# Two residual adapter layers in float32: the low parts of the background chunks move from VectorE to GpSimd

## The chip, the cores and the metric

The kernel runs on one core of one Trainium2 chip. The time is the device time of one execution in microseconds, the median of several runs. TensorE multiplies; ScalarE, VectorE and GpSimd work element by element; SyncE's queue (SPq in the profile) issues every transfer between HBM and SBUF.

## What is computed

Eight samples of 512 tokens with 2048 features pass two layers. Layer 0 adds a low-rank term of rank 16; layer 1 adds a full 2048 x 2048 product, a bias and another low-rank term, each with adapters chosen by the sample:

```python
def _L0_cond_ref(x, A, B, adapter_ids):
    Bx = jnp.einsum('bni,bri->bnr', x, B[adapter_ids])
    return jnp.einsum('bnr,bor->bno', Bx, A[adapter_ids]) * 1.0

def _L1_cond_ref(x, adapter_mapping, W, b, lora_As, lora_Bs):
    base_out = jnp.einsum('bti,oi->bto', x, W) + b
    lora_h = jnp.einsum('bti,bir->btr', x, lora_As[adapter_mapping])
    return base_out + jnp.einsum('btr,bro->bto', lora_h, lora_Bs[adapter_mapping]) * 2.0

x = x + _L0_cond_ref(x, L0_cond_A, L0_cond_B, itok_B_4_50)
x = x + _L1_cond_ref(x, itok_B_0_23, L1_cond_W, L1_cond_b, L1_cond_lora_As, L1_cond_lora_Bs)
```

## The kernel before

Every float32 operand of a large product is split in two: a high part (type fp32r) that ScalarE makes by a copy, and a low part, the operand minus its high part, made on VectorE. TensorE then makes three products for one: high by high, high by low, low by high (lines 495 to 497).

Two samples are handled together in a group, so there are four groups. The large product of a group is cut into seven products of 1024 x 1024 blocks (sums of blocks of W by sums of blocks of x, listed in the table `W_BLOCKS`), and each product into eight steps of 128 output features: 7 x 8 x 4 = 224 steps. A step is 24 matmuls of 128 x 128 by 128 x 512. `where(s)` gives the group g, the product i and the output block o of step s.

Beside the 224 steps lie 96 **background chunks**, numbered z, each a tile of 128 x 1024 (`background(s)` says which chunks TensorE takes in step s). The first 32 are chunks of W for the *images* (W applied to the layer-0 adapters, six matmuls a chunk, lines 447 to 449), two in each of the steps 1 to 16. The other 64 are chunks of x for the *down-projections* (four matmuls a chunk, lines 465 and 466): two in each of the steps 19 to 22, one in each of the steps 24 to 31, and sixteen in each later group, at o = 0, 2, 4, 5 of its products 0 to 3. In a step TensorE takes its first chunk after six matmuls and its second after eighteen.

A chunk goes this way. SyncE loads it into one of two buffers `bg_raw` (line 315; half of the x chunks are read from the tile `resident` and need no load). It waits for that until the low part of the chunk two loads back is done (`bg_ready`). ScalarE makes `bg_hi` (line 557) once the chunk has landed and TensorE has used chunk z - 2 (`bg_used`). Then comes `bg_lo` (line 657), and TensorE may start. There are two buffers each of `bg_raw`, `bg_hi` and `bg_lo`.

Each engine's instructions run in the order in which they are written. VectorE's turn for step s is: add the finished step s - 1 out of PSUM (`add`), the low part of the next weights (`split_w`, line 630), in some steps a sum and a low part of x (`sum_x` line 646, `split_x` line 652), the sum of two W blocks (`sum_w`, line 626, first group only), the low parts of the next step's background chunks, and `complete` (line 693). SyncE's queue is in order too: while it waits for `bg_ready`, the stores of W sums, the loads of W and x behind it and the copies of adapter rows (`load_rows`, lines 372 and 374, with a register load from line 343 before each) stand.

GpSimd does nothing in this kernel but four memsets of constants at the start.

Of the kernel before, what the change touches and what calls it, by code (L numbers as in the profile page):

```python
# [8 lines left out]
ALU = mybir.AluOpType  # L9
# [23 lines left out]
STEPS = GROUPS * PER_GROUP  # L33
# [20 lines left out]
def where(s):  # L54
    g, rest = divmod(s, PER_GROUP)
    return (g, *divmod(rest, H))
# [7 lines left out]
def background(s):  # L64

    if s >= STEPS:
        return []
    g, i, o = where(s)
    if g:
        places = (0, 2, 4, 5)  # L70
        return [IMAGE + 16 * g + 4 * i + places.index(o)] if i < 4 and o in places else []
    if 1 <= s <= 16:
        return [2 * s - 2, 2 * s - 1]
    if 19 <= s <= 22:
        return [IMAGE + 2 * (s - 19), IMAGE + 2 * (s - 19) + 1]
    return [IMAGE + 8 + s - 24] if 24 <= s <= 31 else []


def chunk(z):

    return (None, z) if z < IMAGE else (turn((z - IMAGE) // 8), (z - IMAGE) % 8)


def streamed(z):

    n, k = chunk(z)
    return n is None or (k < 4) == (n % 2 == 1)
# [47 lines left out]
def build(nc, x, ids0, ids1, a0, a0_down, b0, w, w_rows, bias, a1, b1, mask, w_sums, images, out):  # L135
    with ExitStack() as ctx:
        def sb(name, shape, dt, stack=ctx):
            return stack.enter_context(nc.sbuf_tensor(name, shape, dt))
# [4 lines left out]
        def sem(name):  # L143
            return ctx.enter_context(nc.semaphore(name))
# [8 lines left out]
        bg_hi = [sb(f"bg_hi{k}", [P, 2, T], F32R) for k in range(2)]  # L153
        bg_lo = [sb(f"bg_lo{k}", [P, 2, T], F32R) for k in range(2)]
# [67 lines left out]
        bg_hi_ready = sem("bg_hi_ready")  # L222
        bg_ready = sem("bg_ready")
# [13 lines left out]
        block = ctx.enter_context(nc.Block())  # L237

        def f32(ap):
            return ap.bitcast(F32)  # L240
# [11 lines left out]
        def bg_source(z):  # L252
            n, k = chunk(z)
            if streamed(z):
                return bg_raw[STREAM[z] % 2][:, :, :]
            return resident[n % 2][:, 2 * (k % 4):2 * (k % 4) + 2, :]
# [263 lines left out]
        def _(act):  # L520
# [10 lines left out]
            def split_x(p, r):  # L531
                i, q = p % PRODUCTS, CH * p + r
                if i in STAGED:
                    act.wait_ge(x_summed, staged_number(p, r) + 1)
                else:
                    act.wait_ge(resident_loaded[1 if i == 3 else 0][r], DMA * (p // PRODUCTS + 1))
                if q >= X_PARTS:
                    before, part = divmod(q - X_PARTS, CH)
                    if part < 2:
                        act.wait_ge(x_used, 2 * before + part + 1)  # L540
                    else:
                        act.wait_ge(step_done, H * (before + 1))
                if q in (4, 5):

                    act.wait_ge(across_done, 1)
                    act.wait_ge(a0_ready, 1)
                act.activation(x_hi[q % X_PARTS][:, :, :], x_source(p, r), ACT.Copy).then_inc(x_hi_ready, 1)  # L547
# [49 lines left out]
            for s in range(STEPS):  # L597
# [16 lines left out]
                if o == X_SPLIT_AT[2] and p + 1 < PRODUCTS * GROUPS:  # L614
                    split_x(p + 1, 2)
                    split_x(p + 1, 3)

        @block.vector
        def _(dve):
            def sum_w(s):  # L620
# [7 lines left out]
            def split_w(s):  # L628
                dve.wait_ge(w_hi_ready, s + 1)
                dve.tensor_tensor(w_lo[s % W_PARTS][:, :, :], w_one[s % W_ONES][:, :, :],  # L630
                                  f32(w_hi[s % W_PARTS][:, :, :]), ALU.subtract).then_inc(w_ready, 1)

            def sum_x(p, r):
                g, i = divmod(p, PRODUCTS)
                if i not in STAGED:
                    return
                stage, cs = x_stage[r % 2][:, :, :], slice(2 * r, 2 * r + 2)
                if i == 0:
                    for k in range(2):
                        dve.wait_ge(resident_loaded[k][r], DMA * (g + 1))  # L640
                    if CH * p + r >= 2:
                        dve.wait_ge(x_ready, last_staged(p, r) + 1)
                    dve.tensor_tensor(stage, resident[0][:, cs, :], resident[1][:, cs, :], ALU.add).then_inc(x_summed, 1)
                    return
                dve.wait_ge(x_loaded[r % 2], DMA * (loads_in_slot(p, r) + 1))
                dve.tensor_tensor(stage, stage, resident[1 if i in (2, 6) else 0][:, cs, :],  # L646
                                  ALU.subtract if i in (1, 6) else ALU.add).then_inc(x_summed, 1)

            def split_x(p, r):
# [1 line left out]
                dve.wait_ge(x_hi_ready, q + 1)  # L651
                dve.tensor_tensor(x_lo[q % X_PARTS][:, :, :], x_source(p, r),  # L652
                                  f32(x_hi[q % X_PARTS][:, :, :]), ALU.subtract).then_inc(x_ready, 1)

            def split_bg(z):
                dve.wait_ge(bg_hi_ready, z + 1)
                dve.tensor_tensor(bg_lo[z % 2][:, :, :], bg_source(z), f32(bg_hi[z % 2][:, :, :]), ALU.subtract)\  # L657
                   .then_inc(bg_ready, 1)

            def add(s):  # L660

                g, i, o = where(s)
                ps = acc[s % BANKS][:, :]
                a0, b1, mid = (t[:, o, :] for t in sums)
                if i != 6:
                    dve.wait_ge(step_done, s + 1)
                if i == 0:
                    if g:

                        dve.wait_ge(out_stored[o], DMA * 4 * g)  # L670
                    dve.tensor_tensor(a0, ps, resident[0][:, o, :], ALU.add)  # L671
                    dve.tensor_tensor(b1, ps, resident[1][:, o, :], ALU.add).then_inc(bank_free, 1)
                if i == 1:
                    dve.tensor_tensor(b1, b1, ps, ALU.add).then_inc(bank_free, 1)  # L674
                if i == 2:
                    dve.wait_ge(sum_loaded[o], DMA * (2 * g + 1))
                    dve.tensor_tensor(mid, mid, ps, ALU.add)  # L677
                    dve.tensor_tensor(b1, b1, ps, ALU.subtract).then_inc(bank_free, 1)
                if i == 3:
                    dve.tensor_tensor(a0, a0, ps, ALU.add).then_inc(first_added, 1)  # L680
                if i == 4:
                    dve.wait_ge(sum_loaded[o], DMA * (2 * g + 2))
                    dve.tensor_tensor(mid, mid, ps, ALU.add).then_inc(first_added, 1)
                if i == 5:
                    dve.tensor_tensor(a0, a0, ps, ALU.subtract).then_inc(first_added, 1)
# [44 lines left out]
            for s in range(STEPS):  # L730
                g, i, o = where(s)
                p = PRODUCTS * g + i
                if s >= 1:
                    add(s - 1)
                if s + 1 < STEPS:
                    split_w(s + 1)
                if p + 1 < PRODUCTS * GROUPS:
                    if o in X_SUM_AT:
                        sum_x(p + 1, X_SUM_AT.index(o))
                    if o in X_SPLIT_AT[:2]:  # L740
                        split_x(p + 1, X_SPLIT_AT.index(o))
                if s - 1 in LAST:
                    add_down(LAST[s - 1])
                sum_w(s + 2)
                for z in background(s + 1):
                    split_bg(z)
                if s >= 1:
                    complete(s - 1)
                if s == 1:
                    dve.wait_ge(across_done, 1)  # L750
                    dve.wait_ge(mask_loaded, DMA)
                    dve.tensor_tensor(across[:, :], down_ps[:, 0:P], mask_sb[:, :], ALU.mult).then_inc(across_ready, 1)
                if s - 1 in IMAGE_LAST:
                    j = IMAGE_LAST[s - 1]
                    dve.wait_ge(image_done, j + 1)
                    dve.wait_ge(rows_loaded, 2 * NB * DMA * (j // 2 + 1))
                    if j:
                        dve.wait_ge(image_stored, DMA * j)
                    dve.tensor_tensor(image[:, :], image_ps[j % 2][:, :], a0_rows[:, T * (j % 2):T * (j % 2 + 1)],
                                      ALU.add).then_inc(image_ready, 1)  # L760
                if s - 1 in LAST:
                    split_rank_x(LAST[s - 1])
                if s + 1 in FIRST:
                    split_down(FIRST[s + 1])
                if (i, o) in RANK_SPLIT:
                    split_rank(g, RANK_SPLIT[i, o])
                if o == X_SPLIT_AT[2] and p + 1 < PRODUCTS * GROUPS:
                    split_x(p + 1, 2)
                    split_x(p + 1, 3)
# [38 lines left out]
```

## Time and profile before

| | |
|---|---|
| median of 3 runs | 1461.14 us (1460.78 to 1465.53) |
| the profiled execution | 1460.86 us, its span 1459.1 us |
| TensorE busy | 1405.0 us, 96% of the span |
| VectorE busy | 940.4 us, 64% |
| ScalarE busy | 485.7 us, 33% |
| GpSimd busy | 0.2 us |
| mean granted TensorE clock | 0.987 |

The rows further down come from one profiled execution. Times are from the start of the span. PE is the matmuls of TensorE, PEld its weight loads, DVE VectorE, ACT ScalarE, POOL GpSimd, SPq the transfer queue. A row of a timeline gives the start, the length, the engine, the line and the tiles, output before the arrow; in brackets the idle time ahead of it and what ended it. An x2 merges two neighbours.

### The profile page before, as it was taken

To read this page: it belongs to the slowest core of one execution; us is meant where nothing else is said; L and a number is where in the kernel's file an instruction comes from. 1 tells how busy PE (TensorE), PEld (TensorE's weight loads), DVE (VectorE), ACT (ScalarE), POOL (GpSimd) and SP (SyncE) were. 2 spreads that over 40 slices of the span, in tenths; PEclk is the share of its full clock that TensorE was granted. 3 is DMA by queue.
4 is the path that set the end of the run, shared out by engine and by line. 5 is a ranking of instruction groups with operands and counts; after the bars stand their busy time and mean duration, and the time that the engine had idled before them with its cause. 6 is when DMAs were issued, how large, how long until landed. Compare 5 with 4: busy or idle time off the path is not lost.

```text
span 1459.1 us, 15911 instructions
## 1 busy us (share of the span) xinstructions
PE 1405.0 (96%) x5992; PEld 1132.3 (78%) x5992; DVE 940.4 (64%) x991; ACT 485.7 (33%) x491; POOL 0.2 (0%) x4
## 2 busy tenths in 40 slices
PE   3699699999999999999999999999999999999999
PEld 2477478788888888888888888888888888888887
DVE  4587367878676665666656766566666666656662
ACT  3234244433223343333233334332323333332231
POOL 0000000000000000000000000000000000000000
PEclk9799799999999999999999999999999999999999
DMA  8799666899897444456856444457765444357642
GB/s 300 256 334 341 221 222 225 289 363 344 257 355 264 130 143 142 162 188 203 259 199 203 144 135 154 142 181 234 240 208 196 145 154 141 133 177 241 187 164 80
DMA packets 104112, 308.37 MB, mean 211 GB/s; under 512 B 13284, under 2 KB 17508, under 8 KB 104036
## 3 DMA queue, kind: packets, MB, share of 16 engines
q1 hardware_dynamic: 104036, 307.36, 63.1%
q8 instruction: 48, 0.79, 0.2%
q14 instruction: 28, 0.23, 0.1%
HBM read 251.73 MB, written 55.57 MB: 211 GB/s over the span
## 4 chain that ended last, share of the span: by engine, by line
PE 91%; SPq 4%; DVE 2%; issue 1%; DMA 1%; ACT 0%; ACTq 0%
PE acc L495 27%; PE acc L497 27%; PE acc L496 27%; PE acc L479 2%; PE down_ps L465 2%; PE down_ps L466 2%; SPq L343 1%; DMA bg_raw<-w_rows 1%; PE image_ps L447 1%; PE image_ps L448 1%; PE image_ps L449 1%; DVE bg_lo L657 1%; SPq L374 0%; SPq L372 0%; DVE w_one L626 0%
## 5 line engine op out<-in xcount | busy, mean ns | idle before, releaser
L495 PE MATMUL acc<-x_hi,w_hi 128*128 128x512 f32 x1792 | 713.1, 398 | 31.7 <-DVE x_lo L652 17.2
L497 PE MATMUL acc<-x_hi,w_lo 128*128 128x512 f32 x1792 | 709.6, 396 | 0.0
L496 PE MATMUL acc<-x_lo,w_hi 128*128 128x512 f32 x1792 | 709.1, 396 | 0.0
L529 ACT ACTIVATE w_hi<-w_one 128x1024 fp32r<-128x1024 f32 x224 | 237.5, 1060 | 707.2 <-PE acc L497 658.8
L495 PEld LDWEIGHTS acc<-x_hi,w_hi 128*128 128x128 f32 x1792 | 339.2, 189 | 114.5 <-issue 15.2
L496 PEld LDWEIGHTS acc<-x_lo,w_hi 128*128 128x128 f32 x1792 | 338.9, 189 | 80.5 <-issue 1.2
L497 PEld LDWEIGHTS acc<-x_hi,w_lo 128*128 128x128 f32 x1792 | 338.5, 189 | 80.3
L630 DVE TENSOR_TENSOR w_lo<-w_one,w_hi 128x1024 fp32r<-128x1024 f32 x224 | 273.6, 1222 | 110.6 <-ACT w_hi L529 95.8
L652 DVE TENSOR_TENSOR x_lo<-x_stage,x_hi 128x1024 fp32r<-128x1024 f32 x80 | 96.1, 1221 | 46.1 <-ACT x_hi L547 46.1
L693 DVE SCALAR_TENSOR_TENSOR sums<-acc,bias_sb,sums 128x512 f32<-128x512 f32 x128 | 95.6, 747 | 44.8 <-PE acc L479 44.6
L547 ACT ACTIVATE x_hi<-x_stage 128x1024 fp32r<-128x1024 f32 x80 | 83.4, 1056 | 111.3 <-DVE x_stage L646 82.6
L657 DVE TENSOR_TENSOR bg_lo<-bg_raw,bg_hi 128x1024 fp32r<-128x1024 f32 x64 | 77.7, 1221 | 33.7 <-ACT bg_hi L557 33.4
L557 ACT ACTIVATE bg_hi<-bg_raw 128x1024 fp32r<-128x1024 f32 x64 | 67.2, 1054 | 88.7 <-DMA bg_raw<-w_rows 59.1
L646 DVE TENSOR_TENSOR x_stage<-x_stage,resident 128x1024 f32<-128x1024 f32 x64 | 78.0, 1218 | 3.2 <-DMA x_stage<-x 3.2
L677 DVE TENSOR_TENSOR sums<-sums,acc 128x512 f32<-128x512 f32 x32 | 21.9, 686 | 69.4 <-PE acc L497 69.4
L626 DVE TENSOR_TENSOR w_one<-w_one,w_two 128x1024 f32<-128x1024 f32 x40 | 48.7, 1218 | 23.1 <-DMA w_two<-w 23.1
L465 PE MATMUL down_ps<-bg_hi,down 128*128 128x512 f32 x128 | 50.6, 396 | 0.5 <-DVE bg_lo L657 0.5
L479 PE MATMUL acc<-rank_x,rank_w 96*128 96x512 f32 x128 | 51.0, 398 | 0.0
L466 PE MATMUL down_ps<-bg_lo,down 128*128 128x512 f32 x128 | 50.4, 393 | 0.0
L680 DVE TENSOR_TENSOR sums<-sums,acc 128x512 f32<-128x512 f32 x32 | 22.0, 686 | 41.0 <-PE acc L497 41.0
L674 DVE TENSOR_TENSOR sums<-sums,acc 128x512 f32<-128x512 f32 x32 | 21.9, 684 | 35.4 <-PE acc L497 35.3
L671 DVE TENSOR_TENSOR sums<-acc,resident 128x512 f32<-128x512 f32 x32 | 22.0, 687 | 33.3 <-PE acc L497 33.3
(44 smaller groups left out, 543.4 us busy)
## 6 DMA issues: line engine op xcount, KB each, us to landing
w_one<-w_sums SPq DMA_DIRECT2D x120, 512.0 KB, 3.3
w_one<-w SPq DMA_DIRECT2D x104, 512.0 KB, 5.2
x_stage<-x SPq DMA_DIRECT2D x64, 512.0 KB, 4.5
out<-sums SPq DMA_DIRECT2D x128, 256.0 KB, 4.4
w_two<-w SPq DMA_DIRECT2D x40, 512.0 KB, 8.0
w_sums<-w_one SPq DMA_DIRECT2D x40, 512.0 KB, 6.5
resident<-x SPq DMA_DIRECT2D x32, 512.0 KB, 6.3
bg_raw<-w_rows SPq DMA_DIRECT2D x32, 512.0 KB, 5.7
```

The source lines that it names most:

```text
L465: pe.matmul(down_ps[:, :], weights, hi[:, u, :], start=(c == 0), stop=False)
L466: mm = pe.matmul(down_ps[:, :], weights, lo[:, u, :], start=False, stop=(c == C - 1))
L479: pe.matmul(acc[s % BANKS][:, :], rank_w[:, P * o:P * (o + 1)], rank_x[side][:, :], start=False, stop=True, skip_group_check=True).then_in ...
L495: pe.matmul(ps[:, :], w_hi[ws][:, c, :], hi, start=(c == 0), stop=False)
L496: pe.matmul(ps[:, :], w_hi[ws][:, c, :], lo, start=False, stop=False)
L497: mm = pe.matmul(ps[:, :], w_lo[ws][:, c, :], hi, start=False, stop=(c == H - 1))
L529: act.activation(w_hi[s % W_PARTS][:, :, :], w_one[s % W_ONES][:, :, :], ACT.Copy).then_inc(w_hi_ready, 1)
L547: act.activation(x_hi[q % X_PARTS][:, :, :], x_source(p, r), ACT.Copy).then_inc(x_hi_ready, 1)
L630: dve.tensor_tensor(w_lo[s % W_PARTS][:, :, :], w_one[s % W_ONES][:, :, :], f32(w_hi[s % W_PARTS][:, :, :]), ALU.subtract).then_inc(w_read ...
L652: dve.tensor_tensor(x_lo[q % X_PARTS][:, :, :], x_source(p, r), f32(x_hi[q % X_PARTS][:, :, :]), ALU.subtract).then_inc(x_ready, 1)
L657: dve.tensor_tensor(bg_lo[z % 2][:, :, :], bg_source(z), f32(bg_hi[z % 2][:, :, :]), ALU.subtract)\
L693: dve.scalar_tensor_tensor(out=tile, in0=acc[s % BANKS][:, :], scalar=bias_sb[:, f:f + 1], in1=tile, op0=ALU.add, op1=ALU.add).then_inc(ba ...
```

## The change

GpSimd gets an instruction stream of its own: for every chunk, in order, it waits for `bg_hi_ready`, subtracts, and raises `bg_ready`. The same subtraction leaves VectorE's stream. Tiles, shapes, types, semaphores and their counts stay; the streams of TensorE, ScalarE and SyncE are the same instruction by instruction. Code below the new block has moved down by a few lines.

```diff
+        @block.gpsimd
+        def _(pool):
+            for s in range(STEPS):
+                for z in background(s):
+                    pool.wait_ge(bg_hi_ready, z + 1)
+                    pool.tensor_tensor(bg_lo[z % 2][:, :, :], bg_source(z), f32(bg_hi[z % 2][:, :, :]), ALU.subtract)\
+                        .then_inc(bg_ready, 1)
+
         @block.vector
         def _(dve):
...
-            def split_bg(z):
-                dve.wait_ge(bg_hi_ready, z + 1)
-                dve.tensor_tensor(bg_lo[z % 2][:, :, :], bg_source(z), f32(bg_hi[z % 2][:, :, :]), ALU.subtract)\
-                   .then_inc(bg_ready, 1)
...
                 sum_w(s + 2)
-                for z in background(s + 1):
-                    split_bg(z)
                 if s >= 1:
                     complete(s - 1)
```

VectorE's turn for step 10, before (131.6 to 140.2 us of the trace), up to the first row of the next turn; a digit at a name is the number of its buffer:

```order
L674 TENSOR_TENSOR sums1<-sums1,acc3 128x512
L630 TENSOR_TENSOR w_lo1<-w_one1,w_hi1 128x1024
L646 TENSOR_TENSOR x_stage1<-x_stage1,resident1 128x1024
L652 TENSOR_TENSOR x_lo3<-x_stage1,x_hi3 128x1024
L626 TENSOR_TENSOR w_one2<-w_one2,w_two0 128x1024
L657 TENSOR_TENSOR bg_lo0<-bg_raw0,bg_hi0 128x1024
L657 TENSOR_TENSOR bg_lo1<-bg_raw1,bg_hi1 128x1024
L674 TENSOR_TENSOR sums1<-sums1,acc0 128x512
```

And the same turn with the change:

```order
L677 TENSOR_TENSOR sums1<-sums1,acc3 128x512
L638 TENSOR_TENSOR w_lo1<-w_one1,w_hi1 128x1024
L654 TENSOR_TENSOR x_stage1<-x_stage1,resident1 128x1024
L660 TENSOR_TENSOR x_lo3<-x_stage1,x_hi3 128x1024
L634 TENSOR_TENSOR w_one2<-w_one2,w_two0 128x1024
L677 TENSOR_TENSOR sums1<-sums1,acc0 128x512
```

The two `bg_lo` rows are gone from it, and nothing else has moved. GpSimd's whole stream behind its four memsets, with the change:

```order
L618 UNCONDITIONAL_BRANCH
L623 ISA
L623 TENSOR_TENSOR bg_lo<-bg_raw,bg_hi 128x1024 x36
L623 TENSOR_TENSOR bg_lo<-resident,bg_hi 128x1024 x8
L623 TENSOR_TENSOR bg_lo<-bg_raw,bg_hi 128x1024 x8
...
L623 TENSOR_TENSOR bg_lo<-bg_raw,bg_hi 128x1024 x4
```

All 96 stand there, in the order of z. At the edge from product 2 to product 3 of the first group (steps 24 and 25, 251.6 to 263 us) VectorE's stream before reads:

```order
L705 TENSOR_TENSOR rank_sum<-down_ps,rank_sum 32x512
L626 TENSOR_TENSOR w_one1<-w_one1,w_two1 128x1024
L657 TENSOR_TENSOR bg_lo0<-resident0,bg_hi0 128x1024
L709 TENSOR_TENSOR rank_x1<-rank_sum,rank_x1 32x512
...
L652 TENSOR_TENSOR x_lo3<-resident1,x_hi3 128x1024
...
L630 TENSOR_TENSOR w_lo1<-w_one1,w_hi1 128x1024
L626 TENSOR_TENSOR w_one2<-w_one2,w_two0 128x1024
L657 TENSOR_TENSOR bg_lo1<-resident0,bg_hi1 128x1024
```

With the change:

```order
L708 TENSOR_TENSOR rank_sum<-down_ps,rank_sum 32x512
L634 TENSOR_TENSOR w_one1<-w_one1,w_two1 128x1024
L712 TENSOR_TENSOR rank_x1<-rank_sum,rank_x1 32x512
...
L660 TENSOR_TENSOR x_lo3<-resident1,x_hi3 128x1024
...
L638 TENSOR_TENSOR w_lo1<-w_one1,w_hi1 128x1024
L634 TENSOR_TENSOR w_one2<-w_one2,w_two0 128x1024
```

One `bg_lo` no longer stands ahead of the `x_lo` rows, and one no longer stands last behind `w_one`.

## Rows read from the trace of the kernel before

**Rows 1.** Busy time, TensorE clock, DMA share in four stretches of the span

```profile
core 0: us, PE busy (x) PEld busy (x) DVE busy (x) ACT busy (x) POOL busy (x), PEclk, DMA share, GB/s
50.00:150.00 100.00, 99.18 (x415) 78.94 (x414) 79.62 (x81) 40.19 (x39) 0.00 (x0) 0.98 0.91 325
150.00:174.00 24.00, 10.91 (x33) 7.47 (x32) 6.09 (x6) 3.82 (x4) 0.00 (x0) 0.71 0.68 214
250.00:300.00 50.00, 48.95 (x209) 38.69 (x208) 43.17 (x46) 21.76 (x26) 0.00 (x0) 1.00 0.85 296
400.00:1450.00 1050.00, 1050.00 (x4512) 849.73 (x4512) 665.63 (x711) 345.19 (x352) 0.00 (x0) 1.00 0.56 184
```

**Rows 2.** Waits in 150 to 200 us: total, times, longest

```profile
PE image_ps L447 <- DVE bg_lo L657: 5.6, 1, 5.6
```

**Rows 3.** VectorE by line, 50 to 150 us: busy us, mean ns | idle before

```profile
L657 DVE TENSOR_TENSOR bg_lo<-bg_raw,bg_hi 128x1024 fp32r<-128x1024 f32 x24 | 29.0, 1222 | 15.0 <-ACT bg_hi L557 14.8
L626 DVE TENSOR_TENSOR w_one<-w_one,w_two 128x1024 f32<-128x1024 f32 x12 | 14.6, 1219 | 0.8 <-DMA w_two<-w 0.8
L630 DVE TENSOR_TENSOR w_lo<-w_one,w_hi 128x1024 fp32r<-128x1024 f32 x12 | 14.6, 1216 | 0.0
L646 DVE TENSOR_TENSOR x_stage<-x_stage,resident 128x1024 f32<-128x1024 f32 x5 | 6.1, 1218 | 1.2 <-DMA x_stage<-x 1.2
L652 DVE TENSOR_TENSOR x_lo<-x_stage,x_hi 128x1024 fp32r<-128x1024 f32 x5 | 6.0, 1222 | 3.4 <-ACT x_hi L547 3.4
```

**Rows 4.** Chain of work in time order, 136 to 174 us: start, length, what

```profile
138.00 2.28 DVE bg_lo L657 x2
140.30 0.33 SPq L315
...
161.85 9.15 DMA bg_raw<-w_rows
...
172.11 1.24 DVE bg_lo L657
173.39 0.80 PE image_ps L447
```

**Rows 5.** ScalarE (one row) and VectorE, 127 to 138 us: start, length, line

```profile
137.12 1.06 ACT L557 ACTIVATE bg_hi<-bg_raw 128x1024 fp32r<-128x1024 f32 x1 [0.54 <-DMA bg_raw<-w_rows]
...
127.95 1.23 DVE L657 TENSOR_TENSOR bg_lo<-bg_raw,bg_hi 128x1024 fp32r<-128x1024 f32 x1 [2.29 <-ACT bg_hi L557]
129.83 1.23 DVE L657 TENSOR_TENSOR bg_lo<-bg_raw,bg_hi 128x1024 fp32r<-128x1024 f32 x1 [0.65 <-ACT bg_hi L557]
```

**Rows 6.** VectorE and ScalarE by line, whole span: larger tile, one-input pass

```profile
L557 ACT ACTIVATE bg_hi<-bg_raw 128x1024 fp32r<-128x1024 f32 x64 | 67.2, 1054 | 88.7 <-DMA bg_raw<-w_rows 59.1 <-PE image_ps L449 18.6 <-DMA bg_raw<-x 11.0
...
L727 DVE TENSOR_TENSOR a_lo<-a_raw,a_hi 128x2048 fp32r<-128x2048 f32 x1 | 2.3, 2293 | 5.8 <-ACT a_hi L595 5.8
```

**Rows 7.** Group edge, 253 to 265 us: VectorE, ScalarE, TensorE

```profile
253.32 1.21 DVE L657 TENSOR_TENSOR bg_lo<-resident,bg_hi 128x1024 fp32r<-128x1024 f32 x1
...
258.01 1.04 ACT L557 ACTIVATE bg_hi<-resident 128x1024 fp32r<-128x1024 f32 x1
...
264.33 0.50 PE L465 MATMUL down_ps<-bg_hi,down 128*128 128x512 f32 x1 [0.55 <-DVE bg_lo L657]
```

**Rows 8.** A late background chunk, 479 to 483 us: ScalarE, VectorE, TensorE

```profile
479.02 1.05 ACT L557 ACTIVATE bg_hi<-bg_raw 128x1024 fp32r<-128x1024 f32 x1
...
479.14 1.23 DVE L652 TENSOR_TENSOR x_lo<-x_stage,x_hi 128x1024 fp32r<-128x1024 f32 x1 [1.12 <-ACT x_hi L547]
480.29 1.22 DVE L657 TENSOR_TENSOR bg_lo<-bg_raw,bg_hi 128x1024 fp32r<-128x1024 f32 x1
...
482.15 0.39 PE L465 MATMUL down_ps<-bg_hi,down 128*128 128x512 f32 x1
```

**Rows 9.** A usual background chunk, 507 to 512 us: VectorE, TensorE

```profile
507.47 1.22 DVE L657 TENSOR_TENSOR bg_lo<-resident,bg_hi 128x1024 fp32r<-128x1024 f32 x1
...
511.98 0.39 PE L465 MATMUL down_ps<-bg_hi,down 128*128 128x512 f32 x1
```

## The prediction, written before the changed kernel ran

> **What bounds the kernel now.** Read the stretches first [rows 1]. From 400 to 1450 us TensorE is busy for 1050.00 of 1050 us at full clock, while VectorE is busy for 665.63. No work taken off VectorE can shorten that stretch; it can only be lengthened. From 50 to 150 us, where the image chunks run, TensorE is busy 99.18 of 100 us, VectorE 79.62, the transfers 0.91: everything is nearly full. From 150 to 174 us TensorE stands for 24 - 10.91 = 13.1 us. Around 250 to 300 us it loses 1.05 us. What lies before 50 us (first loads) is not touched: GpSimd would finish chunks 0 and 1 early there, but TensorE takes them in step 1, which starts on weights and transfers.
>
> Second, the chain of 136 to 174 us [rows 4]. It begins with the two low parts on VectorE at 138.0 us, which release SyncE (line 315). From 140.3 to 161.85 us SyncE issues one adapter row after another, then the load of chunk 24 takes 9.15 us, then come `bg_hi`, `bg_lo` at 172.11 and TensorE at 173.39. TensorE waited 5.6 us for that last `bg_lo` [rows 2]. So this chain sets when TensorE goes on, and two `bg_lo` places lie on it: the pair at its head and the one at its end. It also means that small losses of TensorE before 150 us cost nothing by themselves, as it stands afterwards anyway; they cost only what they delay the head of the chain.
>
> Third, the distance between a low part and its first matmul in the saturated stretch. A usual chunk has `bg_lo` from 507.47 to 508.69 and its matmul at 511.98: 3.3 us to spare [rows 9]. Six chunks are late: those at o = 5 of products 0 and 1 in groups 1 to 3, where ScalarE first makes an `x_hi` of the same turn. There `bg_lo` ends at 481.51 and TensorE comes at 482.15: 0.64 us to spare [rows 8].
>
> **What the change removes.** 96 low parts of 1.22 us, 117 us of VectorE. By rows 1 that is worth nothing in the saturated stretch. It can help only where VectorE's queue makes TensorE wait, which is the group edge: chunk 41 has its high part at 258.01 + 1.04 = 259.05, but VectorE reaches its low part so late that TensorE stands 0.55 us at 264.33 [rows 7]. All of the 1.05 us of that stretch goes: -1.0 us.
>
> **What it adds.** 96 GpSimd subtractions of 128 x 1024 with two inputs. No row of this trace has one, so I bound it. VectorE does it in 1.22 us, reading both inputs at once: the lower end. An engine that takes the two inputs and the output one after the other needs three such passes, 3.7 us: the upper end. The nearest rows in between are two one-input passes of ScalarE, 2 x 1.05 = 2.1 us, and VectorE's tile of twice the size, 2.29 us [rows 6]. I take 2.3 us, half of VectorE's rate.
>
> The Trainium skill, GPSIMD Engine Reference, section "Performance versus the Vector engine", has a 2048-element float32 `tensor_tensor` at 4497 ns on GpSimd and 2293 ns on VectorE. This trace agrees on the second to the nanosecond, and has nothing on the first; the estimate for 1024 elements by that page is 2.25 us, which would change the sum below by under half a microsecond.
>
> Now the places, without any disturbance between the two engines.
> (a) End of the chain: 2.3 in place of 1.24 us [rows 4], +1.1 us.
> (b) Head of the chain. Chunk 19 had its low part from 129.83 to 131.05, directly behind chunk 18's at 127.95 [rows 5]. On GpSimd chunk 18 ends at 130.2 and chunk 19 at 132.5, 1.5 us later. Its end releases the load of chunk 21, on which ScalarE waited at 137.12 [rows 5]. So `bg_hi` of 21 ends at 137.12 + 1.5 + 1.06 = 139.7, its low part at 142.0, where it ended at 140.28: +1.7 us for all that SyncE issues behind it. (With an unmoved load it would be two low parts from 136.6 on, 141.2: +0.9.)
> (c) The group edge: -1.0 us, as above.
> (d) The six late chunks: high part ready at 480.07, low part on GpSimd until 482.4, needed at 482.15: 0.25 us each, +1.5 us. The usual chunk, one of 42, ends 1.1 us later and keeps 2.2 of its 3.3 us [rows 9].
> Sum: 1.1 + 1.7 - 1.0 + 1.5 = +3.3 us.
>
> **Do the two engines hold each other up?** Both read SBUF, and in this kernel GpSimd was idle, so no row shows it. The bounds are none and full exclusion (while one subtracts two SBUF tiles, the other waits). Full exclusion, in rows: from 50 to 150 us VectorE's other two-input work from SBUF is 14.6 + 14.6 + 6.1 + 6.0 = 41.3 us, and GpSimd needs 24 x 2.3 = 55.2 us [rows 3]. That is 96.5 us out of 100 on one shared resource. VectorE's remaining 79.6 - 29.0 - 41.3 = 9.3 us (additions out of PSUM) and its 5.4 us of waits [rows 3] would have to fall wholly under GpSimd's time; in an engine that runs in order about half will not, 7.4 us, so the stage takes 103.9 us: +3.9, beside (b)'s 1.7. The bounds of this are 0 and +11. At the end (a) stays +1.1. At the group edge VectorE waits 2.3 us for a chunk where its own took 1.1: (c) becomes +1.2. In the late chunks GpSimd starts only when `x_lo` ends, at 480.37 [rows 8], and ends at 482.67: 0.52 us each, (d) becomes +3.1. Sum: 3.9 + 1.7 + 1.1 + 1.2 + 3.1 = +11.0 us.
>
> The Trainium skill, SBUF — State Buffer, section "Who interferes with whom", says that a VectorE instruction with two SBUF inputs contends with a GpSimd instruction that reads SBUF, and that the second to issue blocks until the first is through. By that rule the time is the second sum, by engines that do not touch each other it is the first. No row here decides between them.
>
> **The forecast and its rivals.**
> 1. Hold-up between the engines, the forecast: profiled 1460.86 + 11.0 = 1471.9, and with the 0.3 us by which the median lies above it 1472. Its own range, from the bounds of the stage term, is 1467 to 1482. For it: both engines need SBUF through the same stage at 96.5 of 100 us, which is where a small effect becomes large. Chance 0.45.
> 2. No hold-up, GpSimd at 2.3 us: +3.3, 1464.5, with 1463 to 1467 for a load that contracts or a ring that lags further. For it: VectorE has slack nearly everywhere, and it is freed from waiting 15.0 us for `bg_hi` inside its queue [rows 3]. Chance 0.32.
> 3. GpSimd at 3.7 us. Without hold-up: (a) +2.4, (b) twice 2.4, (d) 6 x (480.1 + 3.7 - 482.15) = +9.9, (c) near 0: +17, 1478. With it the stage alone gets 24 x 3.7 + 41.3 = 130 us, +30, and the whole over 1500. Two chunks a step would fill GpSimd for 7.4 of some 8.3 us. Chance 0.13.
> 4. Not slower: GpSimd as quick as VectorE (under 1.5 us) and no hold-up. The chain is then unchanged, the late chunks stay covered, and only (c) is left: 1460.1. It decides from about 1.8 us per subtraction, where (d) vanishes and (a) and (b) cost under 1 us together. For it speaks only that no row shows the contrary. Chance 0.10. A gain of more than 0.3% would need 4.4 us, and TensorE's waits that the change could remove at all are those 1.05 us and the 0.8 us of 50 to 150 us [rows 1].
> That the change does not do what it says can be left out: all 96 instructions stand in GpSimd's stream.
>
> **Numbers.** A measurement of this kernel can tell about 0.3%, 4.4 us, from no change. Slower than 1465.5: 0.44 of case 1, all of case 3, 0.06 of case 2: 0.63. Within: most of case 2 and case 4, 0.34. Faster: 0.03. The range goes from 1462.5, just below case 2, to 1484, which takes in case 1 and the milder half of case 3.
>
> **What would show each step.** In the changed profile: the mean of the GpSimd rows (2.3 us). VectorE's means for `w_lo`, `w_one` and `x_lo` in 50 to 150 us, 1.22 now [rows 3]: if they grow, or if its idle time does with GpSimd as the only thing running, there is hold-up; if they stay, case 2. The start of the adapter-row issues, 140.3 us now, should be at about 142 (case 2) or 146 (case 1), the matmul of 173.39 us at about 176 or 180. In the late chunks TensorE should show waits of 0.2 to 0.5 us for `bg_lo`, six times, and none in the other 42. The forecast is wrong if VectorE's rows keep their length, if GpSimd's take over 3 us, or if the whole loss lies behind 400 us.

## The result and the profile after

| | before | after |
|---|---|---|
| median of 4 runs | 1461.56 us | 1483.24 us (1479.79 to 1485.98) |
| profiled span | 1459.1 us | 1480.8 us |
| ratio | | 1.0142, 95% interval 1.0113 to 1.0170 |
| VectorE busy | 940.4 us | 896.3 us |
| GpSimd busy | 0.2 us | 248.2 us |

The change makes the kernel slower by 21.7 us, where +11 was forecast and 1484 was the upper end of the range. First the four stretches of [rows 1], now of the changed kernel (same columns):

```profile
50.00:150.00 100.00, 92.88 (x379) 71.83 (x378) 70.45 (x55) 36.95 (x36) 52.85 (x20) 0.98 0.90 310
150.00:174.00 24.00, 13.62 (x56) 10.33 (x54) 7.97 (x5) 4.12 (x4) 6.08 (x3) 0.79 0.41 119
250.00:300.00 50.00, 46.67 (x199) 36.70 (x198) 40.73 (x35) 20.46 (x23) 19.10 (x8) 1.00 0.66 213
400.00:1450.00 1050.00, 1048.01 (x4499) 845.84 (x4498) 640.27 (x670) 347.10 (x353) 121.75 (x48) 1.00 0.57 187
```

TensorE has lost 99.18 - 92.88 = 6.3 us in the full stretch, and 2 us in the saturated one. Its granted clock is not the reason: 0.98 in the first stretch and 1.00 in the last, before and after. GpSimd took 96 subtractions of 1.22 us off VectorE, 117 us, but VectorE's busy time fell by only 44 us. Most of the missing 73 us is no work. VectorE by line from 50 to 150 us, to be set beside [rows 3]:

```profile
L634 DVE TENSOR_TENSOR w_one<-w_one,w_two 128x1024 f32<-128x1024 f32 x12 | 23.4, 1951 | 2.8 <-DMA w_two<-w 2.8
L638 DVE TENSOR_TENSOR w_lo<-w_one,w_hi 128x1024 fp32r<-128x1024 f32 x11 | 22.8, 2071 | 9.3 <-ACT w_hi L529 9.3
L654 DVE TENSOR_TENSOR x_stage<-x_stage,resident 128x1024 f32<-128x1024 f32 x5 | 8.3, 1655 | 1.3 <-DMA x_stage<-x 1.3
L660 DVE TENSOR_TENSOR x_lo<-x_stage,x_hi 128x1024 fp32r<-128x1024 f32 x5 | 7.4, 1496 | 8.7 <-ACT x_hi L547 8.7
L674 DVE TENSOR_TENSOR sums<-acc,resident 128x512 f32<-128x512 f32 x8 | 5.5, 686 | 5.6 <-PE acc L497 5.6
```

The same subtractions that all took 1.22 us before now take 1951, 2071, 1655 and 1496 ns in the mean. How that comes about is seen in single rows. GpSimd and then VectorE, 86 to 92 us:

```profile
87.70 2.48 POOL L623 TENSOR_TENSOR bg_lo<-bg_raw,bg_hi 128x1024 fp32r<-128x1024 f32 x1 [4.33 <-ACT bg_hi L557]
90.55 2.98 POOL L623 TENSOR_TENSOR bg_lo<-bg_raw,bg_hi 128x1024 fp32r<-128x1024 f32 x1 [0.38 <-ACT bg_hi L557]
```

```profile
87.84 3.42 DVE L634 TENSOR_TENSOR w_one<-w_one,w_two 128x1024 f32<-128x1024 f32 x1
```

`w_one` begins on VectorE at 87.84, while GpSimd works on a chunk until 87.70 + 2.48 = 90.18. It ends at 91.26, 1.08 us later: it has stood until 90.18 and then done its work. The next chunk on GpSimd begins at 90.55, inside that `w_one`, and ends at 93.53, 2.27 us after VectorE was through. The one waits until the other is through, and the profile counts the wait as busy time of the instruction. Of the 39 rows of `w_lo`, `w_one`, `x_lo` and `x_stage` that begin inside a GpSimd subtraction, 38 end 1.08 to 1.16 us after it; the exception stands at the group edge below. Over the whole trace 35 of VectorE's subtractions and sums of 128 x 1024 are longer than 1.3 us; what they have over 1.22 us adds up to 44 us. The additions that read PSUM (`sums<-acc,resident`) keep their 0.68 us.

Now the chain of [rows 4], in the changed kernel:

```profile
144.62 6.64 POOL bg_lo L623 x2
151.28 0.33 SPq L315
...
172.94 9.51 DMA bg_raw<-w_rows
...
183.61 2.36 POOL bg_lo L623
186.01 0.80 PE image_ps L447
```

The pair at its head takes 6.64 us, where VectorE's took 2.28, and ends at 151.26 in place of 140.28: +11.0 us. Both were held, each by a sum or subtraction that VectorE had begun; alone they would take some 4.8 us. From there to the load of chunk 24 SyncE needs 21.7 us, where it was 21.6 before, so the chain's middle is the same. The low part at the end takes 2.36 us in place of 1.24, and TensorE comes at 186.01 instead of 173.39: +12.6 us.

The group edge of [rows 7]. VectorE, then GpSimd, then TensorE:

```profile
267.62 1.20 DVE L634 TENSOR_TENSOR w_one<-w_one,w_two 128x1024 f32<-128x1024 f32 x1
269.04 2.62 DVE L712 TENSOR_TENSOR rank_x<-rank_sum,rank_x 32x512 fp32r<-32x512 f32 x1 [0.21 <-ACT rank_x L580]
...
273.72 4.55 DVE L660 TENSOR_TENSOR x_lo<-resident,x_hi 128x1024 fp32r<-128x1024 f32 x2
```

```profile
267.31 3.80 POOL L623 TENSOR_TENSOR bg_lo<-resident,bg_hi 128x1024 fp32r<-128x1024 f32 x1 [7.83 <-ACT bg_hi L557]
274.57 2.62 POOL L623 TENSOR_TENSOR bg_lo<-resident,bg_hi 128x1024 fp32r<-128x1024 f32 x1 [3.46 <-ACT bg_hi L557]
```

```profile
278.33 0.50 PE L495 MATMUL acc<-x_hi,w_hi 128*128 128x512 f32 x1 [1.68 <-DVE x_lo L660]
...
280.75 0.47 PE L495 MATMUL acc<-x_hi,w_hi 128*128 128x512 f32 x1 [0.75 <-DVE w_lo L638]
```

GpSimd's row of chunk 40 lasts 3.80 us, some 1.4 us longer than alone, and it in turn holds `rank_x`, a small subtraction (0.68 us before), so that its row lasts 2.62 us; chunk 41 holds one of the two `x_lo`. TensorE waits for `x_lo` and for `w_lo`. Here a later start went first: `w_one` begins at 267.62, 0.31 us after GpSimd's row, and is not held; GpSimd ends at 271.11, 2.29 us after `w_one`. So the start of a GpSimd row does not always tell which of the two waits. It came out this way with chunk 40 in four of the runs; why, no run shows. And a late chunk [rows 8]:

```profile
497.63 1.23 DVE L660 TENSOR_TENSOR x_lo<-x_stage,x_hi 128x1024 fp32r<-128x1024 f32 x1 [1.12 <-ACT x_hi L547]
```

```profile
498.62 2.49 POOL L623 TENSOR_TENSOR bg_lo<-bg_raw,bg_hi 128x1024 fp32r<-128x1024 f32 x1 [6.58 <-ACT bg_hi L557]
```

```profile
501.16 0.50 PE L465 MATMUL down_ps<-bg_hi,down 128*128 128x512 f32 x1 [0.36 <-POOL bg_lo L623]
```

TensorE's waits for `bg_lo` from 400 to 1450 us, in its two columns of matmuls and weight loads:

```profile
PEld down_ps L465 <- POOL bg_lo L623: 4.6, 6, 0.8
...
PE down_ps L465 <- POOL bg_lo L623: 2.0, 6, 0.4
```

Six waits, as many as there are late chunks, and no other.

Where the 21.7 us are, by the start of the same step in both traces:

| up to the start of | before | after | lost here | forecast |
|---|---|---|---|---|
| step 12 | 146.65 | 155.05 | 8.4 | |
| chunk 24 (in step 13) | 173.39 | 186.01 | 4.2 | 6.7 with the row above |
| step 14 | 182.16 | 195.55 | 0.8 | 0 |
| step 24 | 254.63 | 270.09 | 2.1 | 0 |
| step 32 | 310.18 | 328.65 | 3.0 | 1.2 |
| step 56 | 449.86 | 468.30 | 0.0 | 0 |
| step 223 | 1449.62 | 1471.34 | 3.3 | 3.1 |

### The profile page after: what moved, and what is told of

It reads as the page before. It is cut to its first block, busy times and chain, and to the rows that moved or that the text cites. A ratio compares the mean times of both kernels' runs of the same rounds, so it can differ in the third digit from the quotient of the medians.

```text
span 1480.8 us, 15913 instructions
## 1 busy us (share of the span) xinstructions
PE 1414.2 (96%) x5992; PEld 1133.5 (77%) x5992; DVE 896.3 (61%) x895; ACT 485.8 (33%) x491; POOL 248.2 (17%) x100
## 4 chain that ended last, share of the span: by engine, by line
PE 81%; DMA 4%; SPq 4%; POOL 3%; DVE 3%; issue 2%; ACT 2%; ACTq 0%
PE acc L495 25%; PE acc L497 25%; PE acc L496 25%; DMA bg_raw<-w_rows 4%; POOL bg_lo L623 3%; PE acc L479 2%; PE down_ps L465 2%; PE down_ps L466 2%; SPq L343 2%; ACT bg_hi L557 1%; DVE w_lo L638 1%; DVE x_stage L654 1%; DMA bg_raw<-x 1%; SPq L372 0%; PE image_ps L447 0%
## 5 line engine op out<-in xcount | busy, mean ns | idle before, releaser
L638 DVE TENSOR_TENSOR w_lo<-w_one,w_hi 128x1024 fp32r<-128x1024 f32 x224 | 291.0, 1299 | 126.7 <-ACT w_hi L529 112.1
L623 POOL TENSOR_TENSOR bg_lo<-bg_raw,bg_hi 128x1024 fp32r<-128x1024 f32 x64 | 164.8, 2580 | 817.1 <-ACT bg_hi L557 817.1
L660 DVE TENSOR_TENSOR x_lo<-x_stage,x_hi 128x1024 fp32r<-128x1024 f32 x80 | 103.4, 1311 | 59.1 <-ACT x_hi L547 59.1
L623 POOL TENSOR_TENSOR bg_lo<-resident,bg_hi 128x1024 fp32r<-128x1024 f32 x32 | 83.2, 2600 | 252.8 <-ACT bg_hi L557 252.8
L654 DVE TENSOR_TENSOR x_stage<-x_stage,resident 128x1024 f32<-128x1024 f32 x64 | 82.3, 1286 | 3.3 <-DMA x_stage<-x 3.3
L634 DVE TENSOR_TENSOR w_one<-w_one,w_two 128x1024 f32<-128x1024 f32 x40 | 61.9, 1548 | 29.2 <-DMA w_two<-w 29.2
L680 DVE TENSOR_TENSOR sums<-sums,acc 128x512 f32<-128x512 f32 x32 | 22.0, 687 | 86.3 <-PE acc L497 86.3
L677 DVE TENSOR_TENSOR sums<-sums,acc 128x512 f32<-128x512 f32 x32 | 21.9, 686 | 53.9 <-PE acc L497 53.8
```

What stands on the lines that cost most here:

```text
L623: pool.tensor_tensor(bg_lo[z % 2][:, :, :], bg_source(z), f32(bg_hi[z % 2][:, :, :]), ALU.subtract)\
```

## The experiments

Two theories stand against each other. *Hold-up*: GpSimd's subtraction and VectorE's subtractions and sums shut each other out of SBUF, and that makes most of the loss. *Length*: a low part now takes 2.4 us in place of 1.2 wherever TensorE or a load waits for it, and the stretched rows of VectorE cost nothing by themselves. All times below are medians beside a median of the kernel before; costs are compared as differences to it. Diffs are against the changed kernel unless said otherwise.

### GpSimd only writes

```diff
-                    pool.tensor_tensor(bg_lo[z % 2][:, :, :], bg_source(z), f32(bg_hi[z % 2][:, :, :]), ALU.subtract)\
-                        .then_inc(bg_ready, 1)
+                    pool.memset(f32(bg_lo[z % 2][:, :, :]), 0.0).then_inc(bg_ready, 1)
```

> GpSimd only writes each bg_lo tile (a memset to zero, 128x1024), it reads nothing from SBUF; the low part of the background chunks is left out of the results. Made to learn how long a write-only GpSimd pass takes (I expect about 1 us) and whether VectorE's rows keep their length beside it. Hold-up by shared reads: VectorE's w_lo, w_one, x_lo stay at 1.22 us in 50 to 150 us although GpSimd works, and the time falls to that of the kernel before or a little below, 1458 to 1463. Length of the GpSimd pass as the only cause: the same time, since the pass is short; but then a VectorE row over 1.3 us here would speak for a hold-up by any GpSimd work.

Measured: 1459.11 us, a single run, beside 1462.26. GpSimd's rows, then VectorE's from 50 to 150 us:

```profile
L623 POOL MEMSET bg_lo<- x96: 951/953/963, 33.5 to 1291.9; 128x1024 f32 x96
```

```profile
L637 DVE TENSOR_TENSOR w_lo<-w_one,w_hi 128x1024 fp32r<-128x1024 f32 x12 | 14.6, 1220 | 2.3 <-ACT w_hi L529 2.3
L633 DVE TENSOR_TENSOR w_one<-w_one,w_two 128x1024 f32<-128x1024 f32 x12 | 14.6, 1220 | 2.8 <-DMA w_two<-w 2.8
```

GpSimd works through the same turns (60 of its memsets begin inside one of VectorE's subtractions and sums of 128 x 1024), and no row on either side is longer than alone. So it is not any GpSimd work that holds VectorE. The 3.2 us below the kernel before may be what freeing VectorE's queue is worth when nothing is given back for it; a single run can't fix it, since the runs of the kernel before themselves lie up to 4.8 us apart (1460.73 to 1465.53).

### GpSimd copies: one input from SBUF

```diff
-                    pool.tensor_tensor(bg_lo[z % 2][:, :, :], bg_source(z), f32(bg_hi[z % 2][:, :, :]), ALU.subtract)\
-                        .then_inc(bg_ready, 1)
+                    pool.tensor_copy(bg_lo[z % 2][:, :, :], f32(bg_hi[z % 2][:, :, :])).then_inc(bg_ready, 1)
```

> GpSimd copies bg_hi into bg_lo: one SBUF input in place of two, one output; the low part is replaced by the high part, so the results differ. Hold-up by GpSimd's reads of SBUF: VectorE's two-input rows are held here too, by the length of the copy (about 1.1 us, so rows up to 2.3 us), mean of w_one in 50 to 150 us about 1.5 us; time 1462 to 1470. If one input does not hold VectorE: rows at 1.22 us and 1459 to 1463.

Measured: 1459.18 us, a single run. Both the time, which lies in the range expected for no hold-up, and the mean of `w_one` from 50 to 150 us, which stayed at 1220 ns, go against the expectation for hold-up: there no copy happened to be under way for long when a VectorE row began. But where one was, it held. GpSimd and VectorE at 264 us:

```profile
264.11 1.15 POOL L623 CAST bg_lo<-bg_hi 128x1024 fp32r<-128x1024 f32 x1 [4.67 <-ACT bg_hi L557]
```

```profile
264.27 2.06 DVE L633 TENSOR_TENSOR w_one<-w_one,w_two 128x1024 f32<-128x1024 f32 x1
```

The copy ends at 265.26, VectorE's `w_one` at 266.33, 1.07 us later: the same pattern as with two inputs. Six VectorE rows were longer than 1.3 us, in sum by 3 us. A read of one tile is enough to shut the other out, but a short pass is seldom in the way.

### As long as the subtraction, without reading

```diff
-                    pool.tensor_tensor(bg_lo[z % 2][:, :, :], bg_source(z), f32(bg_hi[z % 2][:, :, :]), ALU.subtract)\
-                        .then_inc(bg_ready, 1)
+                    lo = f32(bg_lo[z % 2][:, :, :])
+                    pool.memset(lo, 0.0).then_inc(bg_once, 1)
+                    pool.wait_ge(bg_once, 2 * z + 1)
+                    pool.memset(lo, 0.0).then_inc(bg_once, 1)
+                    pool.wait_ge(bg_once, 2 * z + 2)
+                    pool.memset(lo[:, 0, 0:384], 0.0).then_inc(bg_ready, 1)
```

> As e1, but GpSimd writes each bg_lo tile by three memsets one behind the other (two whole, one of 384 columns), some 2.4 us from bg_hi to bg_ready, as long as the subtraction of the changed kernel takes when nothing disturbs it, and without reading SBUF; the low part is left out of the results. Length alone as the cause: the ring and the head of the chain are as late as in the changed kernel, 1480 or more. Hold-up as the larger cause: VectorE rows stay at 1.22 us and only the terms of length remain (end of chain 1.1, head 1.7, six late chunks 1.5, less the 2 to 3 us that e1 gains): 1462 to 1466.

Measured: 1471.27 us (1469.32 to 1472.77) beside 1462.48, ratio 1.0061 [1.0044, 1.0078]. From `bg_hi` ready to `bg_ready` it is 2.5 us, with no VectorE row above 1.23 us. So length alone costs +8.8 us, and both expectations are missed: it lies half way. Against the write-only pass of 0.95 us that is 12 us for 1.5 us more per chunk. What the real subtraction costs beyond it is 21.7 - 8.8 = 12.9 us, although it takes no longer (2.34 to 2.41 us undisturbed); held rows are what its trace has and this one has not, so these 12.9 us are put down to the hold-up. By stretches in its trace: chunk 21, the chain's head, ends at 145.24 (before 140.28, changed kernel 151.26), step 14 starts 7.0 us late (changed kernel 13.4), the group edge *gains* 1.6 us (steps 24 to 32; there the changed kernel loses 3.0), and from step 56 to 223 it loses 2.8 us (changed kernel 3.3). The six late chunks are thus nearly all a matter of length, the edge wholly one of hold-up, and of the image stage length makes about half. The last share is rough: among traces that have the same instructions up to step 14 (the changed kernel, and two runs below with image chunks all on GpSimd) that step is late by 13.4, 12.9 and 10.7 us.

### The copy, twice

```diff
-                    pool.tensor_tensor(bg_lo[z % 2][:, :, :], bg_source(z), f32(bg_hi[z % 2][:, :, :]), ALU.subtract)\
-                        .then_inc(bg_ready, 1)
+                    hi, lo = f32(bg_hi[z % 2][:, :, :]), bg_lo[z % 2][:, :, :]
+                    pool.tensor_copy(lo, hi).then_inc(bg_once, 1)
+                    pool.wait_ge(bg_once, z + 1)
+                    pool.tensor_copy(lo, hi).then_inc(bg_ready, 1)
```

> As e2, but GpSimd copies bg_hi into bg_lo twice, some 2.3 us per chunk, reading one SBUF tile, with a gap between the two copies; the low part is replaced by the high part in the results. In e2 a VectorE subtraction that began inside a GpSimd copy lasted the rest of the copy and 1.08 us more, so one input holds too. Hold-up: more than e5 and, since each hold is half as long as in the changed kernel, less than that: 1468 to 1476. Length alone: the same as e5.

Measured: 1475.39 us (1474.15 to 1476.07), ratio 1.0083 [1.0066, 1.0100], between the write-only pass of equal length and the changed kernel. Thirty VectorE rows are above 1.3 us, by 20 us in sum, where the changed kernel has 35 and 44 us. Undisturbed, its two copies are a little shorter together (2.2 us) than the three memsets (2.5 us), and yet it is the slower of the two: what differs is the read.

### Both on VectorE

Against the kernel before:

```diff
                 dve.tensor_tensor(bg_lo[z % 2][:, :, :], bg_source(z), f32(bg_hi[z % 2][:, :, :]), ALU.subtract)\
+                   .then_inc(bg_once, 1)
+                dve.wait_ge(bg_once, z + 1)
+                dve.tensor_tensor(bg_lo[z % 2][:, :, :], bg_source(z), f32(bg_hi[z % 2][:, :, :]), ALU.subtract)\
                    .then_inc(bg_ready, 1)
```

> The kernel before, with each low part of a background chunk made twice by VectorE, one behind the other: 2.4 us per chunk in VectorE's own queue, GpSimd idle. It is what full exclusion between the engines would be at its worst, since nothing of VectorE can run meanwhile. Hold-up by exclusion: close to the changed kernel or above, 1478 to 1495. If the loss were one of GpSimd's own (its start, its queue), well below: 1470.

Measured: 1491.01 us (1487.3 to 1493.76), ratio 1.0190 [1.0168, 1.0211]. The double work in VectorE's own queue costs 28.5 us, about the same length on GpSimd 21.7. Against this worst case GpSimd wins back 7 us, since its subtractions can run beside VectorE's additions out of PSUM and its waits.

### Image chunks alone, later chunks alone

A function says for each chunk whether GpSimd or VectorE makes it; the one that takes over waits for `bg_ready` of the chunk before.

```diff
+def on_gpsimd(z):
+    return z < IMAGE
```

> Only the 32 image chunks (steps 1 to 16) are made by GpSimd, the 64 later ones by VectorE as before. By the comparison of the two traces (TensorE reaches the first matmul of chunk 24 12.6 us later, chunk 31 13.4 us later) this costs 13 us: 1474.5. If the loss of the first group were one that builds up over all background chunks in proportion (32 of 96), it would be 7: 1468.5.

Measured: 1473.69 us (1473.42 to 1474.55) beside 1462.26, ratio 1.0077 [1.0060, 1.0094]: +11.4 us, nearly as the comparison of traces said (+13; in this run's own trace it is 12.9 up to step 56 and only 0.7 us after it) and not in proportion.

```diff
+def on_gpsimd(z):
+    return z >= IMAGE
```

> Only the 64 chunks for the down-projections are made by GpSimd, the 32 image chunks by VectorE as before. By the traces: +5 us between 205 and 305 us, +3.1 us from six late chunks behind 400 us, so +8: 1469.5. If instead the losses up to 305 us hang on the state that the image stage leaves behind, only +3: 1464.5.

Measured: 1471.00 us (1469.72 to 1471.57), ratio 1.0057 [1.0040, 1.0073]: +8.7 us. The two halves add up to 20.1 us, against 21.7, so nearly all of the later loss comes without the earlier one.

### The chain's own chunks left with VectorE

```diff
+def on_gpsimd(z):
+    return not 18 <= z <= 24
```

> The changed kernel, but chunks 18 to 24 (steps 10 to 13, the head and the end of the chain around the adapter rows) are made by VectorE. If the delay of the chain's head is made in the last two steps ahead of it, most of the 12.6 us at chunk 24 goes: 1472. If it builds up over all steps from 2 on, as the hold-up of a full stage would (TensorE was 5.4 us late at chunk 16), some 7 us of it stays: 1476 to 1478.

Measured: 1480.63 us (1479.62 to 1481.61), ratio 1.0120 [1.0103, 1.0136]. Step 14 starts 8.4 us late, where all on GpSimd gave 13.4 (10.7 to 13.4 over the three traces): two to five microseconds come back there, and the rest had built up in the turns before. So the second reading is right for the stage, but the time is above both of its figures, since between steps 24 and 56 this run loses 6.3 us, against 3.0 in the changed kernel. The trace shows where. Two waits of TensorE stand there that the changed kernel has not:

```profile
306.37 0.50 PE L469 MATMUL down_ps<-bg_hi,down 128*128 128x512 f32 x1 [2.05 <-POOL bg_lo L631]
```

```profile
364.54 0.50 PE L483 MATMUL acc<-rank_x,rank_w 96*128 96x512 f32 x1 [1.39 <-DVE sums L703]
```

The first hangs on a late load:

```profile
291.81 11.00 DMA bg_raw<-x
```

The load of the same chunk took 8.9 us in the changed kernel, and 8.0 to 10.2 us in other runs. Before the second VectorE had waited 2.7 us for a load of `w_two`, and GpSimd has no work near it. Whether these loads were slow by chance or because the turns began earlier stays open.

### The group edge left with VectorE

```diff
+def on_gpsimd(z):
+    return z not in (40, 41)
```

> The changed kernel, but chunks 40 and 41, at the edge from product 2 to product 3 of the first group, are made by VectorE again. In the changed kernel TensorE loses 5.1 us between steps 24 and 32 and the chunk before them; the trace shows rank_x held to 2.62 us and two x_lo held to 4.55 us while GpSimd works on 40 and 41. If these two chunks are the cause, 3 to 4 us come back: 1479.5 (before, this edge cost 1 us). If VectorE is simply too full there, nothing comes back: 1483.

Measured: 1479.68 us (1477.96 to 1481.97), beside 1462.34: +17.3, against +21.7. That is 4.4 us less, but only half of it can be put down to the edge. In its trace 1.0 us is lost from step 24 to 32 in place of 3.0: the 3.15 us lost in step 24 are gone. The whole loss there is 18.4 instead of 21.7 us, and 2.7 us of the difference arise in steps 12 and 13, where both programs are the same.

### Only chunks with cover

```diff
+def on_gpsimd(z):
+    return z >= 42 and z not in (51, 55, 67, 71, 83, 87)
```

> GpSimd makes only the 48 chunks that are not on a tight place: from chunk 42 on, without the six late ones; the other 48 are made by VectorE. Hold-up theory: a hold of up to 2.3 us on VectorE or GpSimd costs nothing where TensorE has over 2 us to spare, so the time is that of the kernel before, 1460 to 1463. If every hold cost TensorE something, half of what the later chunks cost would be seen: 1466.

Measured: 1462.86 us (10 runs, 1461.10 to 1464.21) beside 1462.34 (13 runs), ratio 1.0003 [0.9993, 1.0012]. GpSimd's rows there are up to 4.07 us long, and no cost stands out of the noise. That bears out that a hold is paid for only where TensorE has less to spare than it lasts. The move is worth nothing either.

### SyncE's order

The chain of [rows 4] has eight pairs of issues of adapter rows in one block. At the start eight more pairs stand ahead of the bias, and there TensorE waits 14 us in the kernel before:

```profile
49.27 0.79 PE L495 MATMUL acc<-x_hi,w_hi 128*128 128x512 f32 x1 [14.06 <-DVE w_lo L630]
```

To learn whether SyncE's order makes both: against the kernel before, GpSimd idle, `load_rows` takes the samples to load:

```diff
-            load_rows(0)
             sp.dma_start(bias_sb[:, :], bias).then_inc(bias_loaded, DMA)
...
                     store(s - 2)
+                if s < 4:
+                    load_rows(0, (2 * s, 2 * s + 1))
+                if s == 10:
+                    load_rows(1, range(5))
                 for z in background(s + 2):
                     load_bg(z)
...
                     if j == 1:
-                        load_rows(1)
+                        load_rows(1, range(5, NB))
```

> On the kernel before, GpSimd idle: SyncE's issues of the adapter rows no longer stand in one block ahead of the bias and ahead of the loads of chunk 24. The bias comes first, the first 16 row copies go two samples at a time into the turns 0 to 3, the second 16 are begun in turn 10 ahead of the chunk loads, where SyncE waited anyway. If SyncE's order is what makes TensorE stand 14 us at 35 to 49 us and 13 us at 150 to 174 us, most of it goes, less what the transfers can't bring sooner: 1438 to 1448. If the transfers themselves are the limit there (0.91 busy from 50 to 150 us), the first gain is lost again by 70 us and only the second stays: 1450.

Measured: 1447.85 us (1446.45 to 1450.86) beside 1462.34, ratio 0.9898 [0.9881, 0.9914]. Step 1 starts at 37.59 in place of 49.27 us. Of these 11.7 us 6.2 are left at step 8, since TensorE now waits for image chunks whose loads come late:

```profile
50.13 0.50 PE L450 MATMUL image_ps<-bg_hi,a_hi 128*128 128x512 f32 x1 [1.61 <-DVE bg_lo L660]
...
62.24 0.80 PE L450 MATMUL image_ps<-bg_hi,a_hi 128*128 128x512 f32 x1 [3.47 <-DVE bg_lo L660]
```

Another 4 us are won by step 14. This is the version that beats both. With the changed kernel's move of all 96 chunks on top of the same order:

> The changed kernel with the same new order of SyncE's issues as e14: all 96 chunks on GpSimd, the adapter rows spread. If the change costs what it does because the chain of adapter rows carries each delay on to chunk 24, it now costs less, about 10 us over e14: 1458. If it is the mutual hold-up in a full stage, whatever sets the pace there, it costs about as much as in the original order, 18 to 22 us: 1466 to 1470.

Measured: 1466.59 us (1466.48 to 1470.40). That is +18.7 us over the same order without the change, close to the +21.7 in the old order. The one long block of issues is thus not needed for the loss; it is where the loss showed in the old order.

## Why the prediction came out as it did

**What bounds the kernel**: right. The saturated stretch lost only at the six late chunks. It also held that TensorE's losses before 150 us are not added to the end, since TensorE stands there anyway: the 12.6 us at chunk 24 are those of the chain (11.0 at its head, 0.1 in its middle, 0.4 more for the load, 1.1 for the low part), and the 8.4 us at step 12 do not come on top.

**The length of GpSimd's subtraction**, taken as 2.3 us: measured 2.34 to 2.41 us where nothing disturbed it. Right.

**Hold-up against no hold-up**: the forecast's case is the one that holds. Exclusion is shown by single rows, by the write-only pass that lifts it and by the copy that brings it back. The Trainium skill, SBUF — State Buffer, section "Who interferes with whom", says both of it: that VectorE with two SBUF inputs contends with a GpSimd instruction that reads SBUF, and not with one that only writes it. These runs agree on each half: 3.42 us rows beside a reading GpSimd, 1.22 us beside one that writes. On who waits, the prediction took the second to issue; by the starts of the rows that came out in 38 of 39, and not for `w_one` at 267.62.

**(a), the chain's end**, +1.1: measured 2.36 in place of 1.24, +1.1. Right.

**(b) and the stage term**, 1.7 + 3.9 = 5.6 us at the chain's head: measured +11.0. This term was mis-sized by half, in two ways. For the length I followed only the last two turns back and had 1.7; the experiment with length alone gives +5.0 at that place, because each load waits for the low part of two loads before, turn after turn, and the ring of load, `bg_hi`, `bg_lo` lags more and more. In its trace the low parts of chunks 3, 11, 17 and 21 end 1.2, 2.0, 3.6 and 5.0 us later than before, in the changed kernel 3.8, 5.4, 8.5 and 11.0 us. There TensorE waits at the first matmuls of chunks 2, 4, 8, 10, 12, 18 and 20, for 0.2 to 2.3 us each. For the hold-up I took half of 14.7 us as not overlapped and compared the sum with 100 us; but a hold also delays what is in the other engine's queue. `w_lo` and `w_one`, held to 2.0 us in the mean, release ScalarE and TensorE, and those release the next chunk. That this is how the rest came about is read from the traces and was not tested by itself; of the +11.0 some 2.4 us are within what two executions differ by (+8.5 in the trace of the run with the edge on VectorE, whose instructions are the same up to there). The bound of +11 for the stage had covered it.

**(c), the group edge**, +1.2: measured +3.0 from step 24 to 32, and 2.1 us before step 24, where I had nothing. What failed was to count only one held instruction per chunk: at the edge each of the two chunks held one of VectorE's (`rank_x` by 2.0 us, `x_lo` by 2.2 us). The 2.1 us before step 24 are mostly one wait of 1.8 us of TensorE, at 236 us, for the low parts of `down` on VectorE, a place the prediction did not look at. That the change frees VectorE's queue here was right, and worth more than the -1.0 us forecast: with length alone the edge gains 1.6 us. With chunks 40 and 41 left with VectorE 2.0 of the 3.0 us are gone.

**(d), the six late chunks**, +3.1: measured +3.3 from step 56 on, six waits. The price was right, and the order of events too: the low part ends at 501.11, 2.25 us after `x_lo` does (498.86), as assumed. Its split was not. The prediction had 1.5 us for length and 1.6 for the hold-up; the run with length alone, at 2.44 us a chunk, loses 2.8 us there, and the hold-up adds 0.5. The high part is ready only 0.3 us before `x_lo` ends, so there is little for a hold to add. That the sum fits is partly luck.

**The rivals.** Case 2 (+3.3) misses for both reasons: there is hold-up, and the ring's own lag is larger. Case 3 and case 4 fall with the measured length. The direction and the mechanism held. The size did not: +11 for +21.7. 1483.2 lies outside the range of 1467 to 1482 that stood beside case 1, and the bounds of the stage term (0 and +11 in place of 3.9) give only 1468 to 1479. It lies inside the stated range because 1484 was set to take in the milder half of case 3, a GpSimd subtraction of up to 3.7 us; that case did not occur, so this was luck.

## What to carry to other kernels

Work that is moved from VectorE to GpSimd is not gone from VectorE when both read SBUF: price each moved instruction as a hold of up to its full length on whatever two-input instruction comes next, and ask what that one releases (here 96 of 2.4 us held 35 large rows, by 1.3 us in the mean). Count then the places where the consumer has less to spare than the hold lasts; the covered chunks (3.3 us to spare in [rows 9]) showed no cost, and no gain where TensorE is saturated. Where a buffer ring paces a stage, follow an added length round the ring over all turns, not over the last one. And look at what the full stage waits for in the first place: here 1% lay in the order of SyncE's issues, for which no engine had to change.

## What the runs showed of the hardware

- A VectorE instruction of 128 x 1024 with two SBUF inputs that begins while GpSimd reads SBUF ends about 1.08 us after GpSimd's instruction does (87.84 + 3.42 against 90.18; 264.27 + 2.06 against 265.26), and its row has the wait in its length, up to 3.43 us. A GpSimd subtraction that begins inside such a VectorE instruction ends 2.2 to 2.3 us after it. One VectorE row in the changed kernel (267.62) began 0.31 us after GpSimd's and was not held; GpSimd was.
- One SBUF input on GpSimd is enough for that (the copies); a GpSimd memset into SBUF neither holds nor is held (0.951 to 0.963 us for all 96, 60 of them begun inside a VectorE instruction).
- VectorE's additions with one input from PSUM stay at 0.68 us beside GpSimd, and those with the bias at 0.75 us.
- On tiles of 128 x 1024 float32 GpSimd takes 0.95 us for a memset, 1.04 us for a copy and 2.34 to 2.41 us for a subtraction.
